# Selective scan of layer 0: 128 channels of one state per step, against 8 channels of 16 states per step

## The diff under test

A step now holds 8 channels x 16 states on the partitions, and a piece has 16 such steps. B and C of a piece are the same for every step: they are loaded once, repeated over the partitions by a transfer. What has to be spread in each step is now delta (TensorE, fp32, a strip of K = 32 rows, both halves) and delta*u: by TensorE and VectorE in 11 of the 16 steps, and by a broadcast transfer from HBM with the product on GpSimd in the other 5. The decay has two PSUM buffers. TensorE issues both halves of the next delta and then both halves of delta*u of the step after. The sum over states is a matmul into 32 output rows, four steps together. The copies of the carry go from GpSimd to ScalarE; the copies of C on ScalarE are gone. In the branch stage B and C are stored in fp32 without the split.

```diff
-    PROD_BUFS = 4
+    PROD_BUFS = 7
+    SUB = 8
+    STRIP = 32
...
-                        for part in range(3):
-                            sp.dma_start(split[part * 2 * N:(part + 1) * 2 * N, g % 2, :], bc_rows_of(g, part))\
-                              .then_inc(loaded[g % 2], 16)
+                        sp.dma_start(b_rep[:, g % 2, :], bc_rows_of(g, 0)).then_inc(bc_loaded[g % 2], 16)
+                        sp.dma_start(c_rep[:, g % 2, :], bc_rows_of(g, 1)).then_inc(bc_loaded[g % 2], 16)
...
+            ON_POOL = (2, 5, 8, 11, 14)
+            AHEAD = 3
+            LAG = 6
...
+                    def decay_rows(s, j):
+                        g, q = s // N, s % N // QUAD
+                        last = pe.matmul(da_ps[s % 2][:, j, :], sel[strip_of(s), q, :],
+                                         delta[strip_of(s), g % 2, half_of(j)], start=True, stop=True)
...
+                    def du_of(s, j):
+                        g, q = s // N, s % N // QUAD
+                        last = pe.matmul(du_ps[:, j, :], sel[strip_of(s), q, :], du[strip_of(s), g % 2, half_of(j)],
+                                         start=True, stop=True)
...
+                        for j in range(2):
+                            for t in range(QUAD):
+                                last = pe.matmul(y_ps[t * STRIP:(t + 1) * STRIP, j, :], wsum[:, q, :],
+                                                 prod[:, (QUAD * quad + t) % PROD_BUFS, half_of(j)],
+                                                 start=(q == 0), stop=(q == QUAD - 1))
+                        last.then_inc(st["y_done"], 1)
...
+                    for s in range(S + LAG - QUAD + 1):
+                        one, two = s + 1, s + 2
+                        if one < S:
+                            if s >= 1:
+                                pe.wait_ge(st["scan_done"], s)
+                            if one % N == 0:
+                                pe.wait_ge(st["delta_done"], one // N + 1)
+                            if two < S and not on_pool(two):
+                                decay_rows(one, 0)
+                                decay_rows(one, 1)
+                                pe.wait_ge(st["dbu_done"], dve_until[one])
+                                pe.wait_ge(st["v_copied"], halves)
+                                if two % N == 0:
+                                    pe.wait_ge(st["du_done"], two // N + 1)
+                                du_of(two, 0)
+                                du_of(two, 1)
+                            else:
+                                decay_rows(one, 0)
+                                decay_rows(one, 1)
...
+                        if s >= LAG and (s - LAG) % QUAD == 0:
+                            sum_y((s - LAG) // QUAD)
...
-                        if s + 1 < G * N:
+                        if s + 1 < S and not on_pool(s + 1):
                             times_b(s + 1)
...
-                        pool.tensor_copy(carry[:, n:n + 1], hs[:, s % 3, end:end + 1]).then_inc(st["carried"], 1)
...
+                    times_b(pool_steps[0])
+                    for s in range(S):
                         g, n = s // N, s % N
...
+                        times_c(s)
+                        if s + AHEAD < S and on_pool(s + AHEAD):
+                            times_b(s + AHEAD)
+                        if g + 1 < G and n == TIMES_AT:
+                            times_u(g + 1)
```

More of the change, by code:

```diff
@@ L212, in layer0 @@
         avg128 = sb("avg128", [C, C])
-        select = sb("select", [6 * N, 2 * N, C], BF16)
+        sel = sb("sel", [C, C // STRIP, C])
+        wsum = sb("wsum", [C, C // STRIP, STRIP])
         taps = sb("taps", [C, 9])
@@ L235, in layer0 @@
         work = sb("work", [C, 4, T])
[L236 to L239, removed]
+        b_rep = sb("b_rep", [C, 2, T])
+        c_rep = sb("c_rep", [C, 2, T])
+        dbu = sb("dbu", [C, 2, T])
+        dbu_pool = sb("dbu_pool", [C, 3, T])
         hs = sb("hs", [C, 3, T])
-        cs = sb("cs", [C, 3, T])
         prod = sb("prod", [C, PROD_BUFS, T])
@@ L435, in _ @@
                     for q in range(GROUPS):
[L436 to L441, removed]
+                        sp.wait_ge(st["bc_kept"], q + 1)
+                        sp.dma_start(bc_rows[q * C:(q + 1) * C, :], hs[:, q % 2, :]).then_inc(stored[q % 2], 16)
+                    for done in stored:
                         sp.wait_ge(done, 16 * GROUPS // 2)
@@ L450, in _ @@
                 def _(dve):
[L451 to L463, removed]
                     def turn(q):
@@ L484, in _ @@
                     dve.wait_ge(st["low"], Q)
[L485 to L496, removed]
+                    for q in range(Q):
+                        turn(q)
                 @block.tensor
@@ L573, in _ @@
                         if i == 6:
[L574 to L581, removed]
+                            keep_bc(0)
+                    for q in range(1, GROUPS):
+                        keep_bc(q)
             st.end()
@@ L586, in scan_stage, with on_pool @@
             st = Stage(nc, "l0c", [
-                "split_even", "split_odd",
-                "dt_ready", "dt_copied", "abs_done", "exp_done", "ln_done", "delta_done", "du_done",
-                "b_ready", "dbu_done", "da_done", "scan_done", "c_ready", "c_copied",
+                "bc_even", "bc_odd", "spread_0", "spread_1", "spread_2", "kept_even", "kept_odd",
+                "v_ready", "v_copied", "abs_done", "exp_done", "ln_done", "delta_done", "du_done",
+                "decay_ready", "du_ready", "da_done", "dbu_done", "dbu_pool_done", "scan_done",
                 "carried", "prod_done", "y_done", "y_kept"])
[L591 to L596, removed]
+            da_ps, du_ps, y_ps = [banks[:, 0:2, :], banks[:, 2:4, :]], banks[:, 4:6, :], banks[:, 6:8, :]
+            bc_loaded = [st["bc_even"], st["bc_odd"]]
+            spread = [st["spread_0"], st["spread_1"], st["spread_2"]]
+            kept = [st["kept_even"], st["kept_odd"]]
+            S = G * N
+            QUAD = C // STRIP
+            ON_POOL = (2, 5, 8, 11, 14)
+            V_AT = (2, 5)
+            KEEP_AT = 4
+            SOFT_AT = 4
+            SUM_AT = 8
+            TIMES_AT = 9
+            AHEAD = 3
+            LAG = 6
+            def on_pool(s):
+                return s % N in ON_POOL
+            dve_steps = [s for s in range(S) if not on_pool(s)]
+            pool_steps = [s for s in range(S) if on_pool(s)]
+            dve_until = [sum(1 for n in range(s + 1) if not on_pool(n)) for s in range(S)]
+            pool_until = [sum(1 for n in range(s + 1) if on_pool(n)) for s in range(S)]
             def half_of(half):
@@ new lines, in _ @@
+                        sp.dma_start(c_rep[:, g % 2, :], bc_rows_of(g, 1)).then_inc(bc_loaded[g % 2], 16)
+                        sp.wait_ge(st["du_done"], g + 1)
+                        if g >= 2:
+                            sp.wait_ge(st["dbu_pool_done"], len(ON_POOL) * (g - 1))
+                        sp.dma_start(du_rows[g % 2 * C:(g % 2 + 1) * C, :], du[:, g % 2, :])\
+                          .then_inc(kept[g % 2], 16)
+                        sp.wait_ge(kept[g % 2], 16 * (g // 2 + 1))
@@ new lines, in _ @@
+                        for m, n in enumerate(ON_POOL):
+                            at = len(ON_POOL) * g + m
+                            if at >= 3:
+                                sp.wait_ge(st["scan_done"], pool_steps[at - 3] + 1)
+                            first = g % 2 * C + n % QUAD * STRIP + n // QUAD * SUB
+                            sp.dma_start(dbu_pool[:, at % 3, :],
+                                         du_rows[first:first + SUB, :].rearrange("i (a t) -> i a t", a=1)
+                                         .to_broadcast([SUB, N, T])).then_inc(spread[at % 3], 16)
@@ L634, in spread @@
[L634 to L668, removed]
-                                         start=(n == 0), stop=(n == N - 1))
-                        if j == 1:
-                            last.then_inc(st["y_done"], 1)
@@ L673, in _, with strip_of @@
-                    dt_rows(0)
-                    pe.wait_ge(st["dt_copied"], 1)
-                    for s in range(G * N + LAG):
-                        after_c = s < G * N and (s - LAG) % N < N - 1
-                        if s < G * N:
-                            spread_b(s)
-                            prepare(s)
-                        if s >= LAG:
-                            sum_y(s - LAG, 0)
-                            if not after_c:
-                                sum_y(s - LAG, 1)
-                        if s < G * N:
-                            spread_c(s)
-                        if s >= LAG and after_c:
-                            sum_y(s - LAG, 1)
+                    def strip_of(s):
+                        return slice(s % QUAD * STRIP, (s % QUAD + 1) * STRIP)
@@ new lines, in delta_rows, with sum_y @@
+                    def delta_rows(g, j):
```

(178 more changed lines are left out.)

67 lines of the change are left out of this document (29 added, 38 removed).

## What the kernel has to compute

```python
delta = jax.nn.softplus(jnp.einsum('bkrl,kdr->bkdl', dts, dt_w) + dt_b[None, :, :, None])
A = -jnp.exp(A_logs).reshape(K, DI, N)          # K = 4 directions, DI = 128 channels, N = 16 states
def step(h, inp):
    u_t, d_t, B_t, C_t = inp
    dA = jnp.exp(d_t[..., None] * A)
    h = dA * h + (d_t * u_t)[..., None] * B_t[:, :, None, :]
    return (h, jnp.einsum('bkdn,bkn->bkd', h, C_t))
```

## Where the time went without the edit

| quantity | value |
|---|---|
| time, median of 3 runs | 14313.0 us (14305.87 to 14317.67) |
| span of the profiled execution | 14320.8 us |
| PE busy | 11704.0 us (82%) |
| DVE busy | 9960.7 us (70%) |
| POOL busy | 6776.7 us (47%) |
| ACT busy | 6480.7 us (45%) |

### Its profile

How to read it: one execution, slowest core, us unless ns; L and a number is a source line. 1 busy time by engine, 2 the same in 40 slices (tenths; PEclk the granted TensorE clock), 3 DMA queues, 4 the chain that set the end, 5 groups by cost and what they waited for, 6 DMA issues and landing times. The chain is left out here.

```text
span 14320.8 us, 130188 instructions
## 1 busy us (share of the span) xinstructions
PE 11704.0 (82%) x42736; PEld 5151.3 (36%) x42972; DVE 9960.7 (70%) x8023; ACT 6480.7 (45%) x7404; POOL 6776.7 (47%) x5396
## 2 busy tenths in 40 slices
PE   7887887887887788787888788677979889797997
PEld 2222222222222222222222222224425253443997
DVE  6997996997997997998799799555425253442111
ACT  4665664665664665665566566552140413212000
POOL 3774772774773675675477477003517062350000
PEclk9999998999998999999999999888989989898998
DMA  0000001000000000000000000102213031221001
GB/s 28 4 3 15 4 3 34 4 4 15 4 4 25 12 4 5 13 4 23 15 4 3 15 4 3 35 23 76 63 43 93 17 90 32 76 61 37 2 2 48
DMA packets 154454, 340.10 MB, mean 24 GB/s; under 512 B 31568, under 2 KB 69424, under 8 KB 152376
## 3 DMA queue, kind: packets, MB, share of 16 engines
q1 hardware_dynamic: 98456, 180.17, 3.9%
q0 software_dynamic: 55296, 151.07, 3.5%
HBM read 250.26 MB, written 80.76 MB: 23 GB/s over the span
## 5 line engine op out<-in xcount | busy, mean ns | idle before, releaser
L822 POOL TENSOR_TENSOR s_prod<-s_hs,s_cs 128x1024 f32<-128x1024 f32 x2048 | 4828.4, 2358 | 4.9 <-issue 3.1
L668 PE MATMUL p_banks<-s_prod,s_ident 128*128 128x512 f32 x8192 | 4345.6, 615 | 588.8 <-ACT s_cs L725 559.2
L796 DVE TENSOR_TENSOR_SCAN s_hs<-p_banks,s_carry,s_dbu 128x1024 f32<-128x1024 f32 x1536 | 3607.3, 2349 | 109.1 <-ACT p_banks L739 9.5
L739 ACT ACTIVATE p_banks<-s_work,s_a_neg 128x1024 f32<-128x1024 f32 x2048 | 2289.3, 1118 | 2636.7 <-DVE s_hs L796 2633.7
L636 PE MATMUL p_banks<-s_split,s_select 96*128 96x512 bf16 x8192 | 2480.3, 385 | 694.9 <-DVE s_dbu L764 328.0
L764 DVE TENSOR_TENSOR s_dbu<-s_work,p_banks 128x1024 f32<-128x1024 f32 x2048 | 2452.9, 1198 | 101.3 <-PE p_banks L636 100.4
L1552 POOL DMA_INDIRECT s_corners<-corner_table,s_index x1152 | 1285.6, 1116 | 2521.7 <-POOLq L52 1271.4
L725 ACT ACTIVATE s_cs<-p_banks 128x1024 f32<-128x1024 f32 x2048 | 2061.8, 1007 | 189.1 <-PE p_banks L636 189.1
L668 PEld LDWEIGHTS p_banks<-s_prod,s_ident 128*128 128x128 f32 x8192 | 1407.0, 189 | 1877.9 <-ACT s_cs L725 1398.3
L636 PEld LDWEIGHTS p_banks<-s_split,s_select 96*128 96x128 bf16 x8192 | 655.8, 98 | 3463.4 <-DVE s_dbu L764 1780.9
L818 POOL COPY s_carry<-s_hs 128x1 f32<-128x1 f32 x2048 | 488.0, 238 | 2783.7 <-DVE s_hs L796 2783.7
(11 more groups left out here) (249 smaller groups left out, 10150.7 us busy)
## 6 DMA issues: line engine op xcount, KB each, us to landing
s_split<-bc_parts SPq DMA_DIRECT2D x384, 64.0 KB, 1.9
s_x<-x_after_layer SPq DMA_DIRECT2D x48, 512.0 KB, 5.9
s_corners<-corner_table,s_index POOLq DMA_INDIRECT x1152, 2.7
corner_table<-s_rows SPq DMA_DIRECT2D x8, 2178.0 KB
s_u<-x SPq DMA_DIRECT2D x32, 512.0 KB, 6.1
bc_parts<-s_hi_mid SPq DMA_DIRECT2D x64, 256.0 KB, 2.2
bc_parts<-s_split SPq DMA_DIRECT2D x32, 256.0 KB, 2.0
s_ut<-normed SPq DMA_DIRECT2D x8, 1024.0 KB, 7.8
```

The costliest lines, as they stand in the source:

```text
L668: last = pe.matmul(y_ps[:, j, :], ident[:, :], prod[:, s % PROD_BUFS, j * BANK:(j + 1) * BANK], start=(n == 0), stop=(n == N - 1))
L739: act.activation(flat(da_ps), delta[:, g % 2, :], ACT.Exp, scale=a_neg[:, k * N + n:k * N + n + 1]).then_inc(st["da_done"], 1)
L796: dve.tensor_tensor_scan(ordered(hs[:, s % 3, :], g), ordered(flat(da_ps), g), ordered(dbu[:, s % 3, :], g), 0.0 if first else carry[:, n: ...
L822: pool.tensor_tensor(prod[:, s % PROD_BUFS, :], hs[:, s % 3, :], cs[:, s % 3, :], ALU.mult)\
```

## Expected

The prediction took VectorE to bound the scan steps, with TensorE deciding how much gain stays: 14313 - 770 + 400 - 40 = 13903 us, stated as 13920 us, between 13520 and 14780 us.

## Timing with the edit

Change in run time: +11.5%.

The kernel after takes 15953.87 us (15951.13 to 15959.56) beside 14312.62 us before: 1.1148 times as long, 95% interval 1.1133 to 1.1164, 1641 us more. The forecast was 13920 us.

What follows compares the result with a forecast made beforehand.

Steps and rivals of the forecast that it cites:

- VectorE bounds the old steps, and taking 5 of 16 products from it is worth 770 us: Scan steps: VectorE is the bound; 5 products of 1.20 us fewer in each of 128 pieces save 770 us.
- TensorE has 12 us of work in four steps of 13.2 us: Scan steps: if narrow tiles and row strips overlap, TensorE has some 12 us of work per four steps of 13.2 us.
- the slower way out: Scan steps: K = 32 fp32 strips do not overlap, TensorE bounds; 3.9 us a step, 14740 us; chance of slower 0.39.
- Strips may not overlap; if they do, delta and delta*u take 2.6 us: TensorE spreads in scan steps: with overlapping row strips delta and delta*u take about 2.6 us, not 3.4.
- Waits behind the queue give back 400 us, 0.2 us a step: Scan steps: VectorE waits for delta*u behind TensorE's in-order queue, estimated 0.2 us a step, 400 us given back.
- The branch stage without the split saves 40 us, 5 us for each of eight branches: Branch stage: dropping four casts and four subtractions of 1.1 to 1.2 us saves about 5 us eight times, 40 us.

## Afterwards

### Why the prediction was wrong

The forecast was 13920 us, 390 us less than before; the kernel takes 1641 us more than before. The measured cause: **the new layout spreads delta and delta*u with fp32 matmuls over 32 of TensorE's 128 rows, and with so few rows in use TensorE is granted 2.4 GHz for a part of the time only, 1.2 GHz for the rest.** In the same stretch of scan steps the granted clock, as a share of full speed, is 0.67 after, 1.00 before. TensorE, which now has more fp32 work than before, becomes the bound: a step takes 4.43 us in place of 3.67 us, and the eight scan stages make 1607 of the 1641 us.

Two runs show it from two sides. In the new kernel, with the spreads over all 128 rows (each spread row then sums four channels, so the values are other ones) and nothing else changed, the clock came back to 0.97 and the kernel took 15010.6 us, 943 us less, although spreads of different strips could then no longer overlap. In the old kernel, with its sum over the states reading 32 rows in place of 128 and the same matmuls otherwise, the clock in the scan steps fell to 0.52 and the kernel took 19064 us in place of 14315 us. The third case, the new kernel with 64 rows, lies between in clock (0.87) and in time (15649 us). The clock is not the whole loss: near full clock 699 of the 1641 us remain.

Point by point:

- *VectorE bounds the old steps, and taking 5 of 16 products from it is worth 770 us.* Right, and the size too, but only where TensorE leaves it open. With the new layout and the spreads cut to a quarter of their passes, by reading only the upper 16 bits of delta and delta*u, the kernel took 13571 us, 740 us below the old one, at 3.31 us a step with VectorE busy 98.8% of the stretch. In the kernel as changed VectorE has no use of it: VectorE waited 146 us in 700 us for delta*u, and some 42 us more for the exponential.
- *TensorE has 12 us of work in four steps of 13.2 us.* This is the step that failed. In the kernel as changed TensorE was busy 16.7 us in four steps, which took 17.7 us (658 of 700 us, 158 steps). The forecast took its prices from matmuls at clock 1.00, where the two records that the trace shows for one fp32 matmul start 0.43 us apart, and used them for a kernel in which the clock would not be 1.00; at clock 0.50 it is 0.85 us. The forecast gave the clock no term, though the old profile prints it beside each stretch. Even its figure for the slower way out, strips that do not overlap, 3.9 us a step and 14740 us, rests on full clock; and the run closest to that case, with all rows in use, took 4.07 us a step and 15011 us, so that figure was also 270 us too low.
- *Strips may not overlap; if they do, delta and delta*u take 2.6 us.* The doubt was needless, and at full clock the estimate too cautious. Where both are ready, spreads of different strips start about 10 ns apart, which 265 of the 432 records of delta*u did within 0.15 us, and four records each of delta and delta*u pass in about 2 us at clock 1.00. At 1.2 GHz the same pair takes about 3.8 us (from 1504.01 to 1507.79 us in the trace).
- *Waits behind the queue give back 400 us, 0.2 us a step.* The direction was right, the size far too small, and the order of the queue is not the reason by itself: with the same order and the spreads cut to a quarter of their passes VectorE waited 3 us in 600 us for delta*u, at 3.31 us a step. With all rows in use and the clock at 0.97 a step took 4.07 us, 0.4 us more than before the change, with VectorE waiting 144 us in 700 us for delta*u. So TensorE without overlap holds up this layout near full clock as well. Ten steps that ran wholly at clock 1.00 took 36.6 us there, 36.0 us with 64 rows and 36.9 us in the old kernel: with little or no overlap, full clock alone makes these steps hardly faster than the old ones. How long a step would take with full overlap and full clock together was not measured, and the 699 us by which the run with all rows is slower than the old kernel can't be divided between lost overlap and queue order.
- *The branch stage without the split saves 40 us, 5 us for each of eight branches.* It saved nothing in the kernel as changed. The first scan starts at 184.10 us, before at 186.00 us, so 2 us sooner; the first four records of delta, at clock 0.50, alone took 3.8 us. All that lies outside the eight scan stages took 6836 us, before 6809 us. With the short spreads it took 6783 us, 26 us less than before, so a part of the saving may be real. The forecast also miscounted: eight subtractions go in each branch, not four.
- *Both halves of delta before delta*u.* The order of the halves is nearly neutral: alternated, the kernel took 15891 us, 63 us less.

### What to carry to other kernels

Ahead of any sum over TensorE ask what clock the new matmuls will be granted: a matmul over 32 rows costs the same columns as one over 128, uses a quarter of the rows, and here lowered the clock for its neighbours too: a record of the sum over the states, over 128 rows in both, took 1.00 us beside spreads over 32 rows and 0.60 us beside spreads over 128. Spreads over more rows, and fewer passes (bf16 operands, at a loss of precision), are the two ways that gained time here, and the second gave more. Zeros in the selector are enough to use more rows: with 64 rows, half of them zero, the result is the same and the kernel 305 us faster than with 32. And when work is moved off the bounding engine, recompute the engine that takes the lead next, at its lower clock as well.

### What the runs showed of the hardware

The granted clock did not follow the busy share of TensorE. It was 1.00 in a stretch of the old kernel with TensorE busy 83%, 0.67 in the new one with it busy 94%, and 0.52 with it busy 99.6% in the old kernel with its sum over 32 rows; what differed in that one-line change was the number of rows that the fp32 sum used. Rows that meet only zeros in the selector seem to count too: with 64 rows, half of them such rows, the clock was 0.87 in place of 0.67. And the old kernel, at 1.00, had half of its matmuls over 96 rows (bf16). The Trainium skill, page "TensorE: Matmul & The Clock Gate", section "What's actually happening", says that the clock is set by how busy TensorE has been recently. If busy means time with a matmul in flight, these runs disagree; they agree if the rows in use count. Why few rows lower the clock is not shown here, only that they do.

Strips of 32 rows on separate row groups ran fully side by side in fp32 where both were ready, two records to each half, with starts about 10 ns apart at either clock level, and the matmuls queued later did not wait for the earlier ones of the other strip.
